# Two attention cores: the first unit's operands loaded by the block of the projections, the second unit's loads and the causal mask moved

## What was changed

A class `UnitBuffers` holds one unit's buffers, its semaphore and its loads in parts (a q and a k transfer together, v by itself; 7 parts). The buffers of the first unit now live outside of the projections' block, and that block loads them, one part at a time, between its stores, once batch 0 has been stored: in `a1` after every second item from the eleventh, in `f3` after every item from the seventh. In the core, unit 1 is loaded after eight of the first unit's maxima have been taken, and unit 2 after the second half of the first unit's maxima is on its way. The mask of `f3` is made ahead of the ones.

```diff
+class UnitBuffers:
+    def load(self, sp, u, part=None):
+        hs, n = self.hs, 0
+        for c, pairs in enumerate(hs.chunks):
+            for j, (qp, kp) in enumerate(pairs):
+                rows = slice(j * hs.hd, (j + 1) * hs.hd)
+                if part in (None, n):
+                    sp.dma_start(self.q[c][rows], hs.q[u, qp].rearrange("(h d) t -> d h t", d=hs.hd)
+                                 ).then_inc(self.s_in, 16)
+                    sp.dma_start(self.k[c][rows], hs.k[u, kp].rearrange("(h d) t -> d h t", d=hs.hd)
+                                 ).then_inc(self.s_in, 16)
+                n += 1
+        if part in (None, n):
+            sp.dma_start(self.v[:, :, 0:hs.KH * (hs.hd + 1)], hs.v[u]).then_inc(self.s_in, 16)
...
-            for u in range(NB):
-                load(u)
+            sp.wait_ge(s_red, NR + H // 2)
+            load(1)
             for u in range(U):
                 max_rows(u, 0)
                 max_rows(u, 1)
...
-                if u + NB - 1 < U and u >= 1:
+                if u + NB - 1 < U:
                     load(u + NB - 1)
...
         def _(pool):
+            if hs.causal:
+                pool.memset(maskA[:], 0.0).then_inc(s_mask, 1)
+                pool.wait_ge(s_mask, 1)
+                pool.affine_select(out=maskA[:], in_=maskA[:], compare_op=ALU.is_ge, fill=-1e30, base=0,
+                                   pattern=[[-1, P]], channel_multiplier=1).then_inc(s_mask, 1)
+                pool.wait_ge(s_mask, 2)
             for i in range(NB):
...
+                if n == 2 * KD + 2:
+                    for i in range(2):
+                        sp.wait_ge(s_st[i], 16 * KD)
+                        sp.wait_ge(s_vs[i], 16 * UB * TB // 2)
+                if n % 2 == 0 and 0 <= n // 2 - KD - 1 < first.parts:
+                    first.load(sp, 0, n // 2 - KD - 1)
...
+                if n == KD + 2:
+                    sp.wait_ge(s_st[0], 16 * (KD // 2 + 1))
+                    sp.wait_ge(s_st[1], 16 * (KD // 2))
+                    for i in range(2):
+                        sp.wait_ge(s_vs[i], 16 * TB // 2)
+                if 0 <= n - KD - 2 < first.parts:
+                    first.load(sp, 0, n - KD - 2)
```

More of the change, by code:

```diff
@@ L1279, in __init__, with attention_core @@
         self.m = nc.dram_tensor(name + "_max", (self.U, 2, 2, self.H // 2, L), BF16).ap()
-def attention_core(chip, name, hs, add, spare, out=None, parked=None, restore=None):
+class UnitBuffers:
+    def __init__(self, chip, name, hs, st):
+        self.hs = hs
+        V = hs.hd + 1
+        VP = -(-V // 32) * 32
+        rows = [hs.ROWS + 2] + [hs.ROWS] * (len(hs.chunks) - 1)
+        self.q = [chip.sb(f"{name}_q_{c}", [r, hs.H, L], BF16, st) for c, r in enumerate(rows)]
+        self.k = [chip.sb(f"{name}_k_{c}", [r, hs.KH, L], BF16, st) for c, r in enumerate(rows)]
+        self.v = chip.sb(name + "_v", [P, TB, hs.KH * V + VP - V], F32, st)
+        self.s_in = chip.sem(name + "_stack")
+        self.parts = sum(len(c) for c in hs.chunks) + 1
+        self.loads = 2 * self.parts - 1
+    def load(self, sp, u, part=None):
[11 more added lines that the diff above has]
+            sp.dma_start(self.v[:, :, 0:hs.KH * (hs.hd + 1)], hs.v[u]).then_inc(self.s_in, 16)
+def attention_core(chip, name, hs, first, add, spare, out=None, parked=None, restore=None):
     nc, X, XN, ident, identb = chip.nc, chip.X, chip.XN, chip.ident, chip.identb
@@ L1306, in attention_core @@
         R0 = ROWS + 2
-        qS = [[sb(f"q{i}_{c}", [R0 if c == 0 else ROWS, H, L], BF16) for c in range(NCH)] for i in range(NB)]
-        kS = [[sb(f"k{i}_{c}", [R0 if c == 0 else ROWS, KH, L], BF16) for c in range(NCH)] for i in range(NB)]
-        vS = [sb(f"v{i}", [P, TB, KH * V + VP - V]) for i in range(NB)]
+        buffers = [first] + [UnitBuffers(chip, f"{name}_{i}", hs, st) for i in range(1, NB)]
+        qS, kS, vS = [x.q for x in buffers], [x.k for x in buffers], [x.v for x in buffers]
         prob = [[spare[:, (p * G + e) * 2:(p * G + e) * 2 + 2, :] for e in range(G)] for p in range(2)]
@@ L1326, in ps_m @@
             return bank.bitcast(BF16).rearrange("p (q t) -> p q t", q=TB)
-        s_in = [sem(f"stack{i}") for i in range(NB)]
+        s_in = [x.s_in for x in buffers]
         s_one, s_mask = sem("ones"), sem("mask")
@@ L1364, in tile @@
             return (pairs(u, g, p) * G + e) * 2 + j
-        NIN = 2 * sum(len(c) for c in hs.chunks) + 1
+        NIN = first.loads
         @block.sync
@@ L1370, in load @@
             def load(u):
-                i = u % NB
                 if u >= NB:
                     sp.wait_ge(s_pv, 2 * UG * (u - NB + 1) + 2)
[L1374 to L1381, removed]
+                buffers[u % NB].load(sp, u)
             def max_rows(u, hh):
@@ L1405, in _ @@
         def _(pool):
+            if hs.causal:
[4 more added lines that the diff above has]
+                pool.wait_ge(s_mask, 2)
             for i in range(NB):
-                pool.memset(kS[i][0][ROWS:R0], 1.0).then_inc(s_one, 1)
+                pool.memset(kS[i][0][hs.ROWS:R0], 1.0).then_inc(s_one, 1)
                 pool.wait_ge(s_one, 2 * i + 1)
@@ L1412, in _ @@
             if hs.causal:
[L1413 to L1416, removed]
                 def cut(u, g, p):
@@ L1740, in restore_x @@
             sp.dma_start(X[:, at, :], x_dram[:, at, :]).then_inc(s_back, 16)
+    outer = ExitStack()
+    first = UnitBuffers(chip, name + "_core_0", hs, outer)
     with ExitStack() as st:
@@ L1894, in _ @@
                              ps_v[:, t % 2, :].rearrange("p (h d) -> p h d", d=hs.hd)).then_inc(s_vc, 1)
-    attention_core(chip, name + "_core", hs, add=False, spare=X, parked=s_park, restore=restore_x)
+    attention_core(chip, name + "_core", hs, first, add=False, spare=X, parked=s_park, restore=restore_x)
+    outer.close()
     out_projection(chip, name + "_out", wout, bout, s_back)
@@ L2168, in _ @@
                 sp.wait_ge(s_vs[i], 16 * NT // 2)
-    attention_core(chip, name + "_core", hs, add=True, spare=XN, out=out)
+    attention_core(chip, name + "_core", hs, first, add=True, spare=XN, out=out)
+    outer.close()
 class Gains:
```

## The program it belongs to

```python
q = (x @ Wq).reshape(b, n, N_HEADS, HEAD_DIM)
k, v = jnp.split(ctx @ Wkv, 2, axis=-1)
...
q = apply_axial_rope(q, pos_map)
k = apply_axial_rope(k, ctx_pos_map)
logits = jnp.einsum('bqhd,bkhd->bhqk', q, k) * scale
w = jax.nn.softmax(logits, axis=-1)
attn = jnp.einsum('bhqk,bkhd->bqhd', w, v)
return attn.reshape(b, n, N_HEADS * HEAD_DIM) @ Wout + bout
```

## Baseline

| what | before |
|---|---|
| median of 3 runs (lowest to highest) | 4404.15 us (4403.12 to 4404.55) |
| profiled execution: time, span | 4399.38 us, 4397.7 us |
| busy share of the span: PE, DVE, ACT, POOL | 82%, 67%, 40%, 36% |
| mean granted clock of TensorE | 0.915 of full speed |
| hardware DMA queue: bytes, share of 16 engines | 324.37 MB, 30.3% |

### One profiled run, no edit

One profiled execution on the slowest core, in us unless ns is written; L12 is line 12 of the kernel. 1 busy time (PEld: TensorE's weight loads), 2 busy tenths in 40 slices (PEclk: granted clock), 3 DMA queues, 4 the chain that ended last, 5 costly groups with the idle time before them and its releaser, 6 DMA issues. The chain is left out here.

```text
span 4397.7 us, 46280 instructions
## 1 busy us (share of the span) xinstructions
PE 3615.7 (82%) x15168; PEld 1706.7 (39%) x15168; DVE 2933.9 (67%) x4097; ACT 1767.6 (40%) x2929; POOL 1577.9 (36%) x1094
## 2 busy tenths in 40 slices
PE   6788638999999998767999789765877777689698
PEld 2233215555555555321333344332332322144354
DVE  4888887677788754646887366354656888834463
ACT  4555322222222211333777253354645545321254
POOL 2999943211222100360000100027426999800122
PEclk7899979999999999886999989876988998999899
DMA  3455521133322222156663200010003445401520
GB/s 107 130 135 135 143 76 37 46 97 97 93 75 65 73 65 100 63 123 73 70 73 33 103 6 0 3 60 10 0 7 99 132 133 132 134 34 36 103 53 21
DMA packets 241368, 326.97 MB, mean 74 GB/s; under 512 B 40036, under 2 KB 141158, under 8 KB 240088
## 3 DMA queue, kind: packets, MB, share of 16 engines
q1 hardware_dynamic: 241160, 324.37, 30.3%
HBM read 276.33 MB, written 47.98 MB: 74 GB/s over the span
## 5 line engine op out<-in xcount | busy, mean ns | idle before, releaser
L521 POOL TENSOR_TENSOR m_dB<-m_du,m_BC 128x1024 f32<-128x1024 f32 x256 | 615.0, 2403 | 16.6 <-DVE m_du L553 16.6
L494 ACT ACTIVATE m_dA<-m_delta,m_a_neg 128x512 f32<-128x512 f32 x512 | 350.8, 690 | 486.4 <-DVE m_H_bank L588 419.7
L381 PE MATMUL m_y<-m_H,ident 128*128 128x512 f32 x512 | 294.8, 659 | 165.4 <-DVE m_H L599 165.3
L588 DVE TENSOR_TENSOR_SCAN m_H_bank<-m_dA,m_dB 128x512 f32<-128x512 f32 x256 | 315.0, 1231 | 127.9 <-POOL m_dB L521 103.6
L1611 DVE TENSOR_REDUCE a_core_minus_max<-a_core_a 128x1 f32<-128x512 f32 x512 | 317.0, 683 | 110.6 <-PE a_core_a L1437 110.6
L386 PE MATMUL m_y<-m_H,ident 128*128 128x512 f32 x512 | 293.1, 656 | 77.6 <-POOL m_H L506 77.6
L506 POOL TENSOR_TENSOR m_H<-m_H,m_BC 128x512 f32<-128x512 f32 x256 | 336.9, 1316 | 8.7 <-DVE m_H L593 7.8
L1563 ACT ACTIVATE X<-a_core_s 128x512 f32<-128x512 f32 x512 | 264.6, 603 | 113.4 <-PE a_core_s L1437 113.3
L593 DVE TENSOR_TENSOR_SCAN m_H<-m_dA,m_dB 128x512 f32<-128x512 f32 x256 | 306.5, 1197 | 0.0
L1023 POOL TENSOR_TENSOR ctxT<-ctxT,f_scales 128x1024 f32<-128x1024 f32 x48 | 105.3, 2194 | 531.6 <-DVE ctxT L848 531.6
L1437 PE MATMUL a_core_a<-a_core_k,a_core_q 96*128 96x512 bf16 x512 | 209.2, 411 | 54.3 <-DMA a_core_v<-a_v 42.2
(11 more groups left out here) (394 smaller groups left out, 7913.3 us busy)
## 6 DMA issues: line engine op xcount, KB each, us to landing
m_BC<-bc_rows SPq DMA_DIRECT2D x256, 512.0 KB, 4.9
XN<-in_L_ffn_w_dram SPq DMA_DIRECT2D x72, 256.0 KB, 2.7
ternary<-ctxT SPq DMA_DIRECT2D x96, 128.0 KB, 1.7
a_core_q<-a_q_parts SPq DMA_DIRECT2D x48, 256.0 KB, 18.7
a_core_k<-a_k_parts SPq DMA_DIRECT2D x48, 256.0 KB, 19.4
f_w_tern<-ternary SPq DMA_DIRECT2D x24, 512.0 KB, 6.5
f_core_q<-f_q_parts SPq DMA_DIRECT2D x24, 512.0 KB, 10.9
XN<-in_L_ffn_w_gate_dram SPq DMA_DIRECT2D x24, 256.0 KB, 2.7
```

Source lines behind the costliest of these rows:

```text
L381: pe.matmul(ps_y[:, 0, :], ident[:], HD[n % NH], start=False, stop=True, skip_group_check=True).then_inc(s_ad, 1)
L494: act.activation(dA[:, i % NA, :], delta[b % 2][:, e, :], ACT.Exp, scale=a_neg[:, e, k % N:k % N + 1]).then_inc(s_dA, 1)
L521: pool.tensor_tensor(dB[n % 2][:], du[b % 2][:, h * EH:(h + 1) * EH, :], BC[n % NS][:, 0:1, :].broadcast_to([P, EH, L]), ALU.mult).then_in ...
L588: dve.tensor_tensor_scan(ps_H[:], dA[:, 2 * n % NA, :], dB[n % 2][:, 0, :], 0.0, ALU.mult, ALU.add).then_inc(s_sc, 1)
```

## On the chip

The edit saved 1.8% of the run time.

The changed kernel took 4320.86 us (median of 4 runs, 4319.93 to 4321.57) beside 4403.64 us for the kernel before (4398.81 to 4404.55). The ratio on record is 0.9816, with a 95% interval of 0.9805 to 0.9828: 1.8% faster (the two medians by themselves give 0.9812). The profiled executions are 77.9 us apart (spans of 4397.7 and 4319.8 us), the medians 82.8 us; the profiled execution of before, 4399.38 us, lies near the fast end of its runs. What follows reads the 77.9 us of the traces.

What follows compares the result with a forecast made beforehand. Transfers were taken to bound the kernel at two entries where no engine computes. Gains of 52 us in a1 and 25 us in f3 made 77 us, late stores set against an earlier full clock: 4327 us, range 4314 to 4345 us.

Steps and rivals of the forecast that it cites:

- The first wait: Entry into each core: with unit 0 in place, `a` starts 32.5 us earlier in a1 and 19 us earlier in f3.
- The second wait: Maxima behind one unit's load land near 1991 in a1; first `s` near 1991.5, not 2044; f3's some 6 us wait goes.
- The loads are free in the projections: Projections: DMA engines busy 0.37 of their time, so unit 0's load fits into the rest; only some us taken off.
- Some us of late stores: Projections: the only cost taken off for the added loads, set against an earlier return of TensorE's full clock.
- the forecast's price of the load: Projections of a1: unit 0's load takes 33 us of transfers, a seventh of it every second item.
- the way to slower: Projections: loads delay stores, two-deep buffers hold TensorE, 12.6 us per part in a1; 88 us lost, 4415 us; slower 0.02.
- An earlier return of TensorE's full clock: TensorE's full clock returns earlier; no size given, set against some us of late stores.
- Unit 2's load costs nothing: In the core: unit 2's load falls where every later unit's load falls, and should cost nothing.
- The size: Whole kernel: gains at both entries reach the end, 77 us in total, for 4327 us.

## Looking back

### Why the prediction was right

The main cause of the gain: on entry into each core TensorE, VectorE and ScalarE stood still while transfers ran. Before the change (PE, PEld, DVE, ACT, POOL, granted clock, DMA share, GB/s; first `a1`, then `f3`):

```profile
1946.00:1982.00 36.00, 0.00 (x0) 0.00 (x0) 0.00 (x0) 0.00 (x0) 21.20 (x6) 0.50 1.09 129
...
4082.00:4104.00 22.00, 0.00 (x0) 0.00 (x0) 0.00 (x0) 0.00 (x0) 2.67 (x8) 0.50 0.97 172
```

The change took one unit's load out of that entry (51.7 us over both cores), and cut the loads ahead of the maxima from three units to one (26.1 us). Of the first figure 2.6 us hang on the mask of `f3`: with the mask made last again, `a` started 5.6 us after the last k store there instead of 3.0 us.

- **The first wait: right.** It was forecast that `a` would start 32.5 us earlier in `a1` and 19 us earlier in `f3`. From the last k store to the first `a` matmul, 36.8 us became 4.7 us in `a1` (32.1 us) and 22.6 became 3.0 us in `f3` (19.6 us). With unit 0 loaded on entry and all else changed, the two entries lasted 37.0 and 22.4 us again, and the kernel took 4371.14 us (0.9919 of the time before on the same chip).
- **The second wait: right.** It was forecast that the maxima would land near the end of the `a` phase once one unit's load stood ahead of them, so that 52 us in all would be gained in `a1` and 25 us in `f3`. The sums are 32.1 + 21.1 = 53.2 us and 19.6 + 5.0 = 24.6 us. TensorE's wait for the maxima in `a1` fell from 22.5 to 0.7 us; with units 1 and 2 loaded at once on entry, ahead of the maxima, it was 26.4 us, and the kernel took 4356.58 us (0.9887 of the time before on the same chip).
- **The loads are free in the projections: right, and better than priced.** Some us of late stores were set aside. The projections of `a1` lasted 136.2 us after 136.3 us, with TensorE busy for 69.00 of 69 us around the loads and the DMA share at 0.87, where it was 0.37. The added share is 34.5 us of the DMA engines' time (0.50 of 69 us), and the forecast's price of the load was 33 us. The forecast of a free load rested on spare DMA time. That is half of the reason: with the same loads issued in one burst the projections of `a1` lasted 162.3 us, because one store landed 20.8 us after its issue and the two-deep buffers passed that on. This is the way to slower that was named (late stores that hold up TensorE); with the loads spread over 51 us it did not come.
- **An earlier return of TensorE's full clock: wrong in `a1`, right in `f3`.** In `a1` the granted clock was 0.50 through the whole `a` phase and rose near 2002.0, 10.7 us after the first `s` matmul. Before, the step in matmul times came near 2052.8, 8.8 us after it. The second store of the maxima, issued 12.59 us after the first `s` matmul before, came 13.57 us after it: 1.0 us lost, of the 1.7 us by which the stretch from first to last `s` grew. Runs whose code is the same here differ by as much: with only the mask of `f3` moved back that stretch took 389.5 us instead of 387.5 us. In `f3` the first `s` matmul no longer follows an idle gap and runs at 1.00 instead of about 0.6; that stretch shrank by 1.5 us, and with units 1 and 2 loaded at once, where the gap is back, it was 244.0 us instead of 241.3 us.
- **Unit 2's load costs nothing: nearly.** It was forecast to fall where every later unit's load falls. The store of the maxima behind it landed 10.5 us after its issue (2029.48 to 2039.99) instead of 1.4 us, and the half unit up to the next such store took 25.1 us (2029.48 to 2054.57) where the same half took 24.6 us before. The load of unit 3 did the same before: 10.3 us to landing, and 24.95 us for the half.
- **The size.** 77 us were forecast, 77.9 us show in the traces and 82.8 us between the medians; the profiled execution of before was one of its fastest. No trace places the 4.9 us between the two, which are most of the 6 us by which the time came out below the 4327 us forecast.

### What to carry to other kernels

Where a stage begins with a load that everything waits for, look for a stage ahead of it that leaves the DMA engines partly idle, and price the load by the stores that share its queue, not by the idle share alone. Pace it so that a store's landing still fits the depth of its buffers: two transfers at a time cost nothing here, and 13 at once cost 26 us in the stage with an item every 4.3 us, but 0.2 us in the one with an item every 9.3 us. And a short transfer on the critical path is as late as the bulk loads issued ahead of it by the same engine: issue a bulk load when the unit that needs it is near, not when its buffer is free. Whether issuing the maxima from another engine would do as well was not tried.

### What the hardware showed that had not been expected

- Issuing a transfer itself takes longer once several are under way. In `a1` after the change the first nine loads of unit 1 took 0.32 to 0.45 us each to issue, and the last four 1.34 to 3.44 us; with units 1 and 2 loaded at once, 26 loads ahead of the maxima, their store was issued 18 us after its data was ready. The time from issue to landing does not show this part.
- TensorE stayed at the lower of its two clock levels (a granted clock of 0.50, 1.2 of 2.4 GHz) in a stretch where it was busy for most of the time. Busy time by window after the change, in the `a` phase of `a1` and in the 9 us and 2 us after it:

```profile
1950.00:1991.00 41.00, 37.65 (x68) 7.05 (x68) 38.93 (x66) 1.86 (x2) 21.20 (x6) 0.50 0.88 92
1991.00:2000.00 9.00, 8.68 (x24) 2.09 (x24) 3.81 (x8) 6.42 (x12) 0.00 (x0) 0.50 0.01 2
...
2002.00:2004.00 2.00, 2.00 (x16) 0.67 (x15) 1.75 (x3) 1.61 (x4) 0.00 (x0) 1.00 0.00 0
```

VectorE paces that phase (38.93 of 41.00 us busy for 66 instructions, nearly all of them reductions, 0.59 us each), while matmuls at the lower clock start 0.43 us apart where nothing holds them (1994.95, 1995.37, 1995.80). So the lower clock should cost little in it, which no run shows by itself; it cost the 1.0 us named above in the first microseconds of `s`, where TensorE no longer waits for VectorE.
